# First layer of a two-layer attention and MLP kernel: the out projections one step later, and another order of GpSimd's work inside a step

**Profiler page.** How to read it: one execution, slowest core, us unless ns; L and a number is a source line. 1 busy time by engine, 2 the same in 40 slices (tenths; PEclk the granted TensorE clock), 3 DMA queues, 4 the chain that set the end, 5 groups by cost and what they waited for, 6 DMA issues and landing times. The chain is left out here.

```text
span 2332.0 us, 38456 instructions
## 1 busy us (share of the span) xinstructions
PE 2124.0 (91%) x10535; PEld 1789.9 (77%) x10535; DVE 1655.3 (71%) x2965; ACT 1352.5 (58%) x3637; POOL 1208.0 (52%) x992
## 2 busy tenths in 40 slices
PE   4899999999999655999999999999999999856998
PEld 3688888888888434888888888888888888645887
DVE  4778877877778662787878778787877888764422
ACT  4777777777766243665665656656656666433321
POOL 4877777677675244544545535455445454323400
PEclk8999999999999777999999999999999999876999
DMA  2444343434434311444434344344443443432210
GB/s 77 109 111 113 109 116 104 123 88 123 104 100 120 93 56 40 111 118 112 107 94 120 104 113 107 94 112 111 114 110 100 102 123 82 100 116 92 78 46 28
DMA packets 165904, 231.96 MB, mean 99 GB/s; under 512 B 47281, under 2 KB 77137, under 8 KB 165745
## 3 DMA queue, kind: packets, MB, share of 16 engines
q1 hardware_dynamic: 165744, 229.97, 37.0%
HBM read 114.23 MB, written 6.55 MB: 52 GB/s over the span
## 5 line engine op out<-in xcount | busy, mean ns | idle before, releaser
L90 POOL TENSOR_TENSOR l_probsT_lo<-l_moved,l_probsT_hi 128x512 fp32r<-128x512 f32 (+2 forms) x256 | 274.4, 1077 | 324.5 <-ACT l_probsT_hi L579 294.3
L573 ACT ACTIVATE l_probs<-l_score,l_negtop 128x512 f32<-128x512 f32 x256 | 175.7, 686 | 391.5 <-DVE l_negtop L675 391.2
L90 DVE TENSOR_TENSOR l_probsT_lo<-l_moved,l_probsT_hi 128x512 fp32r<-128x512 f32 (+1 forms) x256 | 265.3, 1036 | 34.8 <-ACT l_probsT_hi L579 30.5
L675 DVE TENSOR_REDUCE l_negtop<-l_score 128x1 f32<-128x512 f32 x256 | 176.1, 688 | 109.1 <-PE l_score L85 107.2
L1130 ACT ACTIVATE l_probs<-l_score,l_negtop 128x128 f32<-128x128 f32 (+3 forms) x256 | 134.9, 527 | 185.4 <-DVE l_negtop L1215 183.5
L83 PE MATMUL l_score<-l_kT_lo,l_qT_hi 128*128 128x512 f32 (+3 forms) x512 | 192.4, 376 | 41.7 <-POOL l_qT_lo L90 18.4
L1215 DVE CUSTOM_DVE_ANT_0 l_score<-l_score,l_mask 128x128 f32<-128x128 f32 (+3 forms) x256 | 126.5, 494 | 141.4 <-PE l_score L85 141.0
L83 PE MATMUL l_general<-l_w_qk_lo,xT_hi 128*128 128x512 f32 x512 | 201.8, 394 | 27.0 <-POOL l_w_qk_lo L90 27.0
L83 PE MATMUL l_out<-l_w_out_lo,l_oT_hi 128*128 128x512 f32 x512 | 209.6, 409 | 17.1 <-DVE l_oT_lo L90 14.3
L85 PE MATMUL l_general<-l_w_qk_hi,xT_hi 128*128 128x512 f32 x512 | 201.6, 394 | 0.0
L84 PE MATMUL l_general<-l_w_qk_hi,xT_lo 128*128 128x512 f32 x512 | 201.4, 393 | 0.0
(11 more groups left out here) (198 smaller groups left out, 6372.3 us busy)
## 6 DMA issues: line engine op xcount, KB each, us to landing
l_moved<-l_blocks SPq DMA_DIRECT2D x1024, 64.0 KB, 2.0
l_moved<-l_blocks SPq DMA_DIRECT2D x512, 80.0 KB, 2.1
l_inv_all<-inv_rows SPq DMA_DIRECT2D x32, 512.0 KB, 4.1
l_raw_out<-l_wo SPq DMA_DIRECT2D x64, 256.0 KB, 4.4
l_inv_all<-inv_rows SPq DMA_DIRECT2D x64, 256.0 KB, 3.8
ffn_w_lo_words<-f_w SPq DMA_DIRECT2D x33, 256.0 KB, 3.0
l_raw_q<-l_wq SPq DMA_DIRECT2D x32, 256.0 KB, 4.4
l_raw_qk<-l_wq SPq DMA_DIRECT2D x64, 128.0 KB, 3.0
```

The lines of the kernel that those rows point to most:

```text
L90: return engine.tensor_tensor(out, full, hi.bitcast(F32), ALU.subtract)
L573: act.activation(probs[:, n % NPR], score[n % 2][:], ACT.Exp, bias=negtop[:, n:n + 1], accum_out=total[:, n:n + 1]).then_inc(s_exp, 1)
L675: dve.tensor_reduce(negtop[:, n:n + 1], score[n % 2][:], AXX, ALU.max, negate=True)\
```

**Starting point.**

- time, median of 3: 2330.39 us (2329.64 to 2333.43)
- the profiled execution's own time: 2334.07 us
- span of the profile: 2332.0 us
- TensorE busy: 2124.0 us (91%)
- VectorE busy: 1655.3 us (71%)
- ScalarE busy: 1352.5 us (58%)
- GpSimd busy: 1208.0 us (52%)

**Task.**

```python
def _L0_attn_ref(hidden_states, Wq, Wk, Wv, Wo):       # NH, NKV, HD = 32, 8, 128
    q = (x @ Wq.T) as 32 heads; k, v = (x @ Wk.T), (x @ Wv.T) as 8 heads
    q = q * cos + _rotate_half(q) * sin
    k = k * cos + _rotate_half(k) * sin
    scores = q @ k.T / sqrt(HD), causal mask, four heads of q share one head of k
    out = softmax(scores) @ v
    return out @ Wo.T
...
x = x + _layernorm(_L0_attn_ref(_layernorm(x), ...))
x = x + _layernorm(_L0_ffn_ref(_layernorm(x), ...))
x = x + _layernorm(_L1_attn_ref(_layernorm(x), ...))
x = x + _layernorm(_L1_ffn_ref(_layernorm(x), ...))
```

**Change tried.** The out projections (and the loads and splits of their weights, `wo`) stand one step later, so a slot's first out projection comes two steps behind the step of its lower half and not one; the whole loop gets one step more at its end. Inside one step GpSimd now takes the lower half of q or k, then the lower half of the moved probabilities, then the weights' lower halves, and only then the sine product and the sum of the rope; before, the rope stood second.

```diff
-MOVE0_AT, LAND0_AT, PV0_AT, OUT0_AT = 8, 16, 21, 25
+MOVE0_AT, LAND0_AT, PV0_AT, OUT0_AT = 8, 16, 21, 26
 END0 = TILES + OUT0_AT
...
-LOADS0 = {("wq", h): 4 * h - 13 for h in range(GH)} | {("wo", h): 4 * h + 21 for h in range(GH)}
+LOADS0 = {("wq", h): 4 * h - 13 for h in range(GH)} | {("wo", h): 4 * h + 22 for h in range(GH)}
...
                     for x, d in m.turns(USES0, n, 6):
                         if x[0] in QK:
                             rope_lo(x, m, d)
-                    for x, d in m.turns(USES0, n, 3):
-                        if x[0] in QK:
-                            rope_add(x, m, d)
                     for slot, e in landing(m, n - 1):
                         if e % 2:
                             landed_lo(m, slot, e)
                     for x, d in m.turns(LOADS0, n, 1):
                         work(x, m, d)
+                    for x, d in m.turns(USES0, n, 3):
+                        if x[0] in QK:
+                            rope_add(x, m, d)
```

**After the run.** About level: a run takes 0.38% less time than it did.

| | before | after |
|---|---|---|
| median | 2331.87 us (9 runs, 2329.64 to 2339.7) | 2323.89 us (9 runs, 2321.21 to 2328.16) |
| ratio | | 0.9962, 95% interval 0.9951 to 0.9974 |
| the profiled execution's own time | 2334.07 us | 2323.01 us |
| span of its profile | 2332.0 us | 2321.1 us |
| GpSimd busy | 1208.0 us | 1229.8 us |

What follows compares the result with a forecast made beforehand. TensorE was taken to set the pace in the first layer's attention, busy 93 of 96 us. Sum: 13.7 + 4 - 1 = 17 us off, 2330 to 2313 us; predicted 2314 us, range 2306 to 2326 us.

Steps and rivals of the forecast that it cites:

- the wait for q stays as it is: First layer's attention: TensorE's wait for q's lower half stays at 0.7 us a group under GpSimd's new order, nothing in the sum.
- What the step of distance wins: First layer's attention: one step of about 2.9 us covers TensorE's 13 waits for the scaled output's lower half; 13.7 us go.
- What the clock wins: TensorE's granted clock no longer falls behind those waits: 1.9 us for each of three middle stretches, 4 us counted as won.
- What the end of the phase costs: End of the phase: the added step puts one projection behind the last wait, 0.5 to 1 us against.
- The way to the other side: Out weights' split before the rope's sum delays q's lower half; TensorE waits 22 us, against 17 won: 2335 us; slower 0.05.

**Why the prediction was right in its direction and wrong in its size: the new order's cost stood at nothing.**

The main cause, outright: the change has two halves that work against each other. With the out projections one step later and GpSimd's order left alone the kernel took 2314.0 us, 17.7 us less than before; with the new order as well it took 2323.9 us, 8.9 us less (both by the ratio to the kernel before). The new order gives back 8.8 us, because TensorE then waits 16.0 us for q's lower half between 100 and 740 us of the profile, against 9.4 us without it. In the six middle groups that makes 88.94 us a group and not 87.76, 7.1 us in all; about 1 us more is lost ahead of them and another behind them.

**That the wait for q stays as it is, nothing in the sum: wrong, and this is the miss.** The prediction saw both sides, that GpSimd fills its idle time ahead of the rope and that ScalarE's upper halves come later in the step than the swap, and set them against each other as zero. They differ by 0.8 us at step 8 of a group and by enough to open a wait of 0.37 to 0.47 us at step 24. At step 8 GpSimd saves 0.63 us of idle between the two instructions of k's rope, and two later instructions are shorter, 1.42 for 1.68 and 1.27 for 1.46 us. It pays 1.06 us more until the piece's upper half is there, and two longer instructions, 1.24 for 1.01 and 1.75 for 1.29 us. The place of the rope at the front fits the rows: its input, the swap, ends 1 us before the upper halves do, and TensorE had no slack for q at step 8, where a wait of 0.69 us stood already. Over the six kernels measured, that wait grew by as much as q's lower half came later, to within 0.05 us. The sum was 17 us with this term at zero; with the measured 8.8 us in it, it would have been 8, and 8.9 us were measured.

**What the step of distance wins: right.** It was said that the 13 waits of the out projections for the scaled output's lower half, 13.7 us in all, go entirely, since a step of 2.9 us covers the longest of 1.7 us. They did: none is left in the profile after, nor with the shift alone.

**What the clock wins: right where it was looked for.** Behind the wait of 1.7 us TensorE's granted clock had fallen in three of six groups, to 0.83 of full speed over the 10 us that begin some 2 us before its end, which is 0.17 x 10 = 1.7 us lost by the clock, and these groups were 1.5 us longer. 4 us were put into the sum for it; the six groups before average 90.79 us where those without a fall take 90.03, so 0.76 x 6 = 4.6 us. After the change it fell in none of the six. But in the group ahead of them, behind a wait of 2.7 us, it was 0.83 after the change, and behind a wait of 2.5 us also with the shift alone, where it had been 1.00 before: 1.7 us against, which the sum did not have.

**What the end of the phase costs: near.** 0.5 to 1 us was put in; with the shift alone 0.83 us more pass from the last group's mark to the next phase, and 0.87 us are lost in the first group. With the order too it is 1.81 and 1.88 us.

**That the rest of the sum fits so well is in part luck.** 17 us were forecast for it, and the shift alone won 17.7. Its missing terms go both ways: in the six groups the wait for q grew by 0.3 us a group, 1.7 us against, the clock of the first group took another 1.7, and 0.4 us a group, 2.2 us, were won that no wait of TensorE shows.

**The way to the other side: the wrong place and the wrong size.** It was feared that the out weights ahead of q's rope make TensorE wait in every slot that has them, 22 us. GpSimd does idle for them at two of their four places in a group, 1.64 and 1.87 us, but TensorE shows a longer wait for q only at step 8: with k's rope alone back in front of the pieces and weights its wait was 1.40 us against 0.97 with both ropes there, 0.43 us a group. The larger part, 5.3 us against 3.5, is k's rope behind the moved pieces, which the prediction had left out of its sum.

**Why the two halves are not simply added.** The new order alone, with the out projections where they were, makes the kernel faster by 6.1 us (ratio 0.9974, interval 0.9965 to 0.9983) although the wait for q grows to 16.3 us: the waits for the output stand right behind those for q, fall from 13.7 to 2.4 us, and no longer bring the clock down, which shortens each of the six groups from 90.79 to 89.60 us. Once the shift has taken those waits away, the order has none of them left to save, and its own cost shows. That the waits for the output shrink by more than those for q grow was read and not tested, and of the 6.1 us only 1.5 appear in this phase of the profiled execution, so that figure's origin stays open in part.

**What to carry to other kernels.**

Before an instruction is moved ahead of another on an engine whose program keeps a fixed order, compare when the inputs of the two become ready, and look from which of them a waiting engine is reached: here filling an idle gap with work whose own input came later moved the gap in front of the chain that TensorE waited for. A change with two parts that aim at the same idle time is worth timing in its parts; here one part alone was worth twice both together, 17.7 us against 8.9. And where one engine's chain already ends in a wait of the bottleneck engine, however short, it has no slack: here 0.98 us more on the chain made the wait 1.01 us longer.

**What the runs showed of the hardware.**

Equal waits of TensorE brought its clock down in some groups and left it in others. These are three windows of 10 us around step 25 of three groups before (length, TensorE busy and instructions, weight loads left out, granted clock, DMA share and rate):

```profile
283.00:293.00 10.00, 8.32 (x41) 1.00 0.14 34
373.00:383.00 10.00, 8.33 (x35) 0.83 0.06 22
465.00:475.00 10.00, 8.31 (x32) 0.83 0.09 21
```

The waits in them are 1.68, 1.67 and 1.69 us. Under 1.00 the window holds 41 instructions, under 0.83 it holds 35 and 32 in the same busy time. Microsecond by microsecond, behind the wait that ends at 375.52 us, the second reads:

```profile
376.00:377.00 1.00, 1.00 (x5) 0.66 0.00 0
377.00:378.00 1.00, 1.00 (x3) 0.50 0.00 0
378.00:379.00 1.00, 1.00 (x4) 0.50 0.00 0
379.00:380.00 1.00, 1.00 (x5) 0.63 0.00 0
380.00:381.00 1.00, 1.00 (x6) 1.00 0.00 0
```

So 0.83 is the mean of some 3 us at the lower level, 1.2 GHz, and the rest at the upper, 2.4 GHz. In the changed kernel the wait of 1.54 us at step 8 left the clock at 1.00 in six groups of six. The Trainium skill, in "TensorE: Matmul & The Clock Gate", Part 1 on the HAM clock gate, says that the gate has two states, half and full rate, set by how busy the engine has been, and that what it does varies from run to run; the trace agrees on the two levels, with 0.50 and 1.00 in these rows, and shows the variation within one run, where equal waits brought it down in one group and not in another.

GpSimd's and VectorE's instructions can take longer where they run beside each other, both with two operands in SBUF. In the changed kernel VectorE's lower half of a piece fell beside two of GpSimd's:

```profile
406.86 1.50 DVE L90 TENSOR_TENSOR l_probsT_lo<-l_moved,l_probsT_hi 128x512 fp32r<-128x512 f32 x1
```

It took 0.68 us at the same place before, and GpSimd's lower half of the v weights, partly beside it, 1.75 us and not 1.29. It need not slow both: before, at 462.05 us, GpSimd's sine product took its 1.29 us and VectorE's cosine product, started 0.09 us behind it, 1.74 us, against 0.65 elsewhere. The Trainium skill, in "GPSIMD Engine Reference", section 1, says that the two share their SBUF interfaces and contend when VectorE has two SBUF inputs; the trace agrees, with those 0.46 and 0.82 us. This was part of the price of the new order, and neither the forecast sum nor the way to the other side had it.
